# Row-half scores for the heads of 16, and a seven-block second product in the sparse feed-forward

### Which function is being tuned?

```python
# self-attention of either layer: 32 query heads, 8 key heads, 16 wide, causal
q, k = apply_rope(hidden @ Wq.T), apply_rope(hidden @ Wk.T)
scores = einsum('bhqd,bhkd->bhqk', q, k) / sqrt(16) + causal mask
out = (softmax(scores) @ v) @ Wo.T

# feed-forward of layer 0: in each block of 32 hidden rows only the largest predicted one is used
inter = xf @ c1_w.T @ c2_w.T                       # rank 16
idx = argmax(inter.reshape(tokens, 56, 32), -1) + arange(0, 1792, 32)
h = relu(einsum('bkm,bm->bk', w1[idx], xf))
out = einsum('bk,bkm->bm', h, w2t[idx])
```

### What was edited?

Scores: the head dimension is laid out so that four heads of keys lie in partitions 0 to 63 and four in 64 to 127. Each unit has two causal bf16 products of 512 columns first, and then four products of 64 rows by 256 columns, alternately from the two row halves; Kbd is 256 columns wide. The swapped halves of the rotary turn come from a VectorE shuffle within 32 partitions and no longer from ScalarE copies.

Sparse second product: F4 becomes seven products of 256-wide blocks, each two matmuls of 256 columns, whose operands are blocks of hsel and w2 and sums of them; GpSimd makes four sums of hsel per task and four of w2 per weight set. VectorE adds seven blocks to X and to a held sum, which is added to X three times at the norm. F4 is split into four parts that are placed between the other steps of the next task.

Order: the weight sums of stage 1 are made earlier, the norms of stages 1 and 2 are placed anew, and the first two quarters of stage 3 lie between the parts of the last tasks of stage 2.

```diff
-        s.q, s.kv = self.use("pp", ("act", "dve"), 2)
+        s.q = self.use("pp", ("dve",), 1)[0]
+        s.kv = self.use("pp", ("act", "dve"), 1)[0]
         s.rope = self.ropes
+        s.swap = self.swaps
+        self.swaps += 2
...
-        self.finish_norm()
+        if unit.task.kind != CROSS0 or not unit.task.last_set:
+            self.finish_norm()
...
-            self.after(task)
+            if task.kind != CROSS0:
+                self.after(task)
...
+            if n:
+                self.after(c[n - 1])
...
+        self.after(c[-1])
+        self.feed_forward_0(tasks[2], lambda i: self.quarter(tasks[3][0], i))
...
-            task.f4.ou = self.use("ou", ("dve",), TILES)
+        def f4(task, part):
+            s = self.add("F4", task=task, part=part)
+            s.ou = self.use("ou", ("dve",), 1 if part == 3 else 2)
+            task.d += s.ou
             self.set_done[task.wset] = self.count("ou")
 
         f1(tasks[0])
+        fz(tasks[0])
         for i, task in enumerate(tasks):
-            if i + 1 < len(tasks):
-                f1(tasks[i + 1])
+            following = tasks[i + 1] if i + 1 < len(tasks) else None
+            done = tasks[i - 1] if i else None
+            if following:
+                f1(following)
+            if done:
+                f4(done, 0)
+            if following:
+                fz(following)
+            else:
+                self.turn_norms(0)
+            if done:
+                f4(done, 1)
             f2(task)
-            if i:
-                f4(tasks[i - 1])
+            if not following:
+                before_last(0)
+            if done:
+                f4(done, 2)
             f3(task)
-            if i:
-                self.after(tasks[i - 1])
+            if done:
+                f4(done, 3)
+            if not following:
+                before_last(1)
+            if done:
+                self.after(done)
             self.turn_norms(1)
-        before_last()
-        f4(tasks[-1])
+        for part in range(4):
+            f4(tasks[-1], part)
...
-                pool.tensor_tensor(Kbd[:, r % 2, :].rearrange("p (g k) -> p g k", g=8),
-                                   KT[:, b * SEQ:(b + 1) * SEQ].unsqueeze(1).to_broadcast([P, 8, SEQ]),
-                                   own_head.unsqueeze(2).to_broadcast([P, 8, SEQ]),
+                pool.tensor_tensor(Kbd[:, r % 2, 0:256].rearrange("p (g k) -> p g k", g=4),
+                                   KT[:, b * SEQ:(b + 1) * SEQ].unsqueeze(1).to_broadcast([P, 4, SEQ]),
+                                   own_head.unsqueeze(2).to_broadcast([P, 4, SEQ]),
...
+                if st.kind == "F1" and st.task.group == 0:
+                    task = st.task
+                    w2 = ffn_weights(wslot(task.wset))[1]
+                    b11, b12, b21, b22 = (w2[:, c, h:h + 256] for c in range(2) for h in (0, 256))
+                    t = w2_sums(task.wset)
+                    pool.wait_ge(s_w[task.wset % 2], loaded[task.wset])
+                    pool.tensor_tensor(t[:, 0, :], b12, b11, ALU.subtract).then_inc(s_wsum, 1)
+                    pool.tensor_tensor(t[:, 2, :], b22, b12, ALU.subtract).then_inc(s_wsum, 1)
+                    pool.wait_ge(s_wsum, 4 * task.sub + 1)
+                    pool.tensor_tensor(t[:, 1, :], b22, t[:, 0, :], ALU.subtract).then_inc(s_wsum, 1)
+                    pool.wait_ge(s_wsum, 4 * task.sub + 3)
+                    pool.tensor_tensor(t[:, 3, :], b21, t[:, 1, :], ALU.subtract).then_inc(s_wsum, 1)
+                if st.kind == "F3":
+                    task = st.task
+                    a11, a21, a12, a22 = (hsel[:, task.n % 2, c, h:h + 256] for c in range(2) for h in (0, 256))
+                    t = hsel_sums[:, task.n % 2]
+                    pool.wait_ge(by_dve["sc"], st.sc[0].dve)
+                    if task.n >= 2:
+                        pool.wait_ge(full["ou"], ffn_tasks[task.n - 2].d[-1].n + 1)
+                    pool.tensor_tensor(t[:, 2, :], a11, a21, ALU.subtract).then_inc(s_hsum, 1)
+                    pool.wait_ge(by_dve["sc"], st.sc[1].dve)
+                    pool.tensor_tensor(t[:, 0, :], a21, a22, ALU.add).then_inc(s_hsum, 1)
+                    pool.wait_ge(s_hsum, 4 * task.n + 2)
+                    pool.tensor_tensor(t[:, 1, :], t[:, 0, :], a11, ALU.subtract).then_inc(s_hsum, 1)
+                    pool.wait_ge(s_hsum, 4 * task.n + 3)
+                    pool.tensor_tensor(t[:, 3, :], a12, t[:, 1, :], ALU.subtract).then_inc(s_hsum, 1)
...
-                    act.wait_ge(full["pp"], st.q.n + 1)
-                    swap_halves(st.rope, st.q, 512).then_inc(by_act["pp"], 1)
                     act.wait_ge(full["pp"], st.kv.n + 1)
-                    swap_halves(st.rope + 1, st.kv, P)
...
+            other_half = [lane ^ 16 for lane in range(32)]
...
-                    dve.wait_ge(by_act["pp"], st.q.act)
+                    dve.wait_ge(full["pp"], st.q.n + 1)
+                    if st.rope >= 2:
+                        dve.wait_ge(s_rope, st.rope - 1)
+                    dve.stream_shuffle(SW[:, st.rope % 2, :], ps[:, :], other_half).then_inc(s_swap, 1)
...
+                    if st.rope >= 1:
+                        dve.wait_ge(s_rope, st.rope)
+                    dve.stream_shuffle(SW[:, (st.rope + 1) % 2, 0:P], ps[:, 0:P], other_half).then_inc(s_swap, 1)
...
+                    parts = (held, held, lower[:, :, 0:256], upper[:, :, 256:512], upper[:, :, 256:512],
+                             upper[:, :, 0:256], lower[:, :, 256:512])
+                    for k, u in enumerate(st.ou, 2 * st.part):
+                        dst = parts[k]
+                        dve.wait_ge(full["ou"], u.n + 1)
+                        if k in (1, 4):
+                            dve.wait_ge(by_dve["ou"], u.dve - 1)
+                        src = blocked(bank("ou", u)[:, :], 2)
+                        if k == 0 and task.sub == 0:
+                            dve.tensor_copy(dst, src).then_inc(by_dve["ou"], 1)
+                        else:
+                            dve.tensor_tensor(dst, dst, src, ALU.add).then_inc(by_dve["ou"], 1)
...
+                    if st.stage == 2:
+                        at = st.group * TILES
+                        held = cross_sum[:, st.group, :].rearrange("p (i n) -> p i n", i=2)
+                        for t, h in ((0, 256), (2, 0), (2, 256)):
+                            dst = X[:, at + t:at + t + 2, h:h + 256]
+                            dve.tensor_tensor(dst, dst, held, ALU.add).then_inc(s_xsum, 1)
+                        dve.wait_ge(s_xsum, 3 * (st.group + 1))
...
+                    if task.kind == HD16:
+                        pe.wait_ge(s_cb, 2)
+                        ps = [take("sc", u) for u in st.sc]
+                        for x in range(2):
+                            pe.matmul(ps[x][:, :], ident_h[:, :],
+                                      causal_b[:, :].unsqueeze(1).to_broadcast([P, 8, SEQ]),
+                                      start=True, stop=True)
+                        pe.wait_ge(s_kbd, unit.kbd + 1)
+                        for i in range(2):
+                            for x in range(2):
+                                rows = slice(64 * x, 64 * x + 64)
+                                ins = pe.matmul(ps[x][:, i * 256:(i + 1) * 256], QT[rows, unit.i, 2 * i:2 * i + 2, :],
+                                                Kbd[rows, unit.kbd % 2, 0:256], start=False, stop=True,
+                                                skip_group_check=True)
+                                if i:
+                                    ins.then_inc(full["sc"], 1)
+                        continue
                     for i, u in enumerate(st.sc):
                         ps = take("sc", u)
-                        if task.kind == HD16:
-                            pe.wait_ge(s_kbd, unit.kbd + 1)
-                            pe.wait_ge(s_cb, 2)
-                            b = unit.i
-                            pe.matmul(ps[:, :], QT[:, b, 2 * i:2 * i + 2, :],
-                                      Kbd[:, unit.kbd % 2, :], start=True, stop=False)
-                            ins = pe.matmul(ps[:, :], ident_h[:, :],
-                                            causal_b[:, :].unsqueeze(1).to_broadcast([P, 8, SEQ]),
-                                            start=False, stop=True)
...
-                    for i, u in enumerate(st.ou):
+                    pe.wait_ge(s_hsum, 4 * task.n + 4)
+                    pe.wait_ge(s_wsum, 4 * task.sub + 4)
+                    t, s, h = w2_sums(task.wset), hsel_sums[:, task.n % 2], hsel[:, task.n % 2]
+                    pairs = ((h[:, 0, 0:256], w2[:, 0, 0:256]), (s[:, 1, :], t[:, 1, :]),
+                             (h[:, 1, 0:256], w2[:, 1, 0:256]), (s[:, 2, :], t[:, 2, :]),
+                             (s[:, 0, :], t[:, 0, :]), (h[:, 1, 256:512], t[:, 3, :]),
+                             (s[:, 3, :], w2[:, 1, 256:512]))
```

(111 more changed lines are left out.)

2 lines of the change are left out of this document (removed).

### Where does the old version spend its time?

How to read it: one execution, slowest core, us unless ns; L and a number is a source line. 1 busy time by engine, 2 the same in 40 slices (tenths; PEclk the granted TensorE clock), 3 DMA queues, 4 the chain that set the end, 5 groups by cost and what they waited for, 6 DMA issues and landing times. The chain is left out here.

```text
span 3740.1 us, 40798 instructions
## 1 busy us (share of the span) xinstructions
PE 3619.9 (97%) x15261; PEld 2155.8 (58%) x15288; DVE 2145.9 (57%) x3441; ACT 955.5 (26%) x1950; POOL 992.5 (27%) x877
## 2 busy tenths in 40 slices
PE   7999999999999999999999899999999999999998
PEld 5665667667667667654444566565666654444443
DVE  5775444444444444544444667655453457999995
ACT  3443222222222222221011255333222222000000
POOL 4554443444344343400000355311110110000000
PEclk9999999999999999999999999999999999999999
DMA  4001000000000000100000100011000000111111
GB/s 179 29 1 40 1 29 1 29 1 29 29 1 29 1 29 1 34 15 12 23 12 18 43 12 1 7 44 33 12 27 1 6 6 17 34 34 34 34 29 45
DMA packets 83583, 89.88 MB, mean 24 GB/s; under 512 B 28320, under 2 KB 59424, under 8 KB 82752
## 3 DMA queue, kind: packets, MB, share of 16 engines
q1 hardware_dynamic: 83392, 87.28, 7.6%
HBM read 83.07 MB, written 4.19 MB: 23 GB/s over the span
## 5 line engine op out<-in xcount | busy, mean ns | idle before, releaser
L1439 PE MATMUL pp<-HT,W 128*128 128x512 f32 (+2 forms) x3904 | 1329.3, 493 | 40.0 <-DMA HT<-x_T 13.9
L1439 PEld LDWEIGHTS pp<-HT,W 128*128 128x128 f32 (+1 forms) x3904 | 629.4, 190 | 626.2 <-issue 606.1
L922 POOL TENSOR_TENSOR E<-E,small 128x512 f32<-128x512 f32 x256 | 264.8, 1056 | 1100.6 <-DVE small L1190 1100.6
L1439 PE MATMUL ou<-W,OT 128*128 128x512 f32 x896 | 405.3, 596 | 9.9 <-DVE X L1348 9.2
L1348 DVE TENSOR_TENSOR X<-X,ou 128x512 f32<-128x512 f32 x320 | 217.1, 683 | 179.8 <-PE ou L1439 179.6
L894 POOL TENSOR_TENSOR SW<-SW,AUX 128x512 f32<-128x512 f32 x160 | 210.4, 1315 | 405.4 <-ACT SW L971 405.3
L970 ACT ACTIVATE SW<-pp 64x512 f32<-64x512 f32 x224 | 123.0, 549 | 727.6 <-PE pp L1439 720.4
L1439 PEld LDWEIGHTS ou<-W,OT 128*128 128x128 f32 x896 | 163.0, 190 | 205.3 <-issue 169.9
L1439 PEld LDWEIGHTS pp<-W,HT 128*128 128x128 f32 x2304 | 267.3, 192 | 17.5 <-issue 15.3
L1439 PE MATMUL pp<-W,HT 128*128 128x128 f32 (+1 forms) x2304 | 269.9, 275 | 0.2 <-DVE QT L1239 0.2
L976 ACT ACTIVATE E<-E 128x512 f32<-128x512 f32 x256 | 156.0, 627 | 408.9 <-DVE E L1290 407.8
(11 more groups left out here) (129 smaller groups left out, 4685.7 us busy)
## 6 DMA issues: line engine op xcount, KB each, us to landing
W<-cross_q SPq DMA_DIRECT2D x8, 1024.0 KB, 5.6
W<-cross_o SPq DMA_DIRECT2D x8, 1024.0 KB, 8.6
HT<-x_T SPq DMA_DIRECT2D x4, 1024.0 KB, 11.8
X<-x_tok SPq DMA_DIRECT2D x4, 1024.0 KB, 15.6
HT<-ctx_T SPq DMA_DIRECT2D x4, 1024.0 KB, 15.9
HT<-ctx_T SPq DMA_DIRECT2D x16, 256.0 KB, 4.9
out<-X SPq DMA_DIRECT2D x4, 1024.0 KB, 4.3
W<-w1T SPq DMA_DIRECT2D x7, 512.0 KB, 4.0
```

Source lines behind the costliest of these rows:

```text
L922: pool.tensor_tensor(e3, e3, rinv[:, n % 4, 0:blocks].unsqueeze(2).to_broadcast([P, blocks, 512 // blocks]), ALU.mult).then_inc(s_prob, 1)
L1439: ins = pe.matmul(ps, lhsT, rhs, start=i == 0, stop=i == len(pairs) - 1)
```

### How long did it take before?

| what | value |
| --- | --- |
| median time of 3 runs | 3742.63 us |
| the profiled execution's own time | 3741.92 us |
| its span | 3740.1 us |
| busy: TensorE, weight loads, VectorE, ScalarE, GpSimd | 97%, 58%, 57%, 26%, 27% of the span |
| granted TensorE clock over the span | 0.995 of full speed |
| one VectorE pass from PSUM, 128x512 (line 1290) | 692 ns |
| one GpSimd pass, 128x512 (line 922) | 1056 ns |

### What happened to the run time?

New time over old: 0.9862, so faster.

The changed kernel takes 3690.61 us (median of 4 runs, 3687.24 to 3693.16) where the kernel before takes 3742.77 us (4 runs): a ratio of 0.9862, 95% interval 0.985 to 0.9875, or 52 us less. The forecast was 3672 us, 71 us less.

A forecast was written before the change was run, and what follows sets the result against it. The prediction took TensorE to bound the kernel in both places where the change acts. Its terms, 65 + 13 + 10 - 17 = 71 us off, gave 3672 us, with 3648 to 3702 us to hold 8 times in 10.

The forecast's parts named there:

- the 17 us set against them: Stages 0, 2 and 3: allowance for VectorE's shuffles and adds, softmax chains and GpSimd's chain of sums, 17 us off the gain.
- the scores cost 2.92 us a unit and will cost 1.91, so 65 us are saved: Score products of stages 0 and 3: 187.1 us over 64 units falls to 122.3 us, about 65 us saved.
- The two row halves do overlap: New key products of the scores: 512 instructions of 64x256 take 73.5 us, 144 ns each, because the halves overlap.
- VectorE stands near 90% in the self-attention stages, and softmax chains will show: Stage 3: with TensorE shorter, VectorE stands near 90% and softmax chains show; part of a 17 us allowance.
- 13 us are saved in the second product, and the chain of sums is covered: Stage 2: second product falls from 198.7 to 186 us, 13 us saved; the next first product covers GpSimd's sums.
- The stop of 3 us that the prediction feared in each of 28 tasks: Stage 2: uncovered chain VectorE, GpSimd, F4 stops TensorE; with VectorE bounding stages 0 and 3, about 3750 us; slower 0.04.
- the order gives about 10 us, at the start of stage 3 and at the norms: Start of stage 3, norms of stages 1 and 2: moved quarters and norms give back about 10 us of TensorE idle.

### Why was the prediction right in direction and range, and 19 us too hopeful?

The direction and the range (3648 to 3702 us) held; the sum behind 3672 us did not, since its largest term was mis-sized. The main cause of the 52 us is in three parts: the scores in row halves, with the shuffle for the copies, give 26 us by themselves (3742.2 to 3716.4 us with that part alone), the new order of stage 1 gives 12 us (3703.0 us with it undone, 3690.6 us with it), and the seven-block second product gives 5 us net (3695.4 us with eight products again). The other 9 us belong to the rest of the order and to how the parts meet; they were not separated. That the total came so near is in part luck: the scores gave 23 us less than forecast and the losses, 16 and 13 us, came to more than the 17 us set against them, but the second product's gain and the order gave more.

- **Step: "the scores cost 2.92 us a unit and will cost 1.91, so 65 us are saved." This failed.** The price was a group's busy time divided by its count, the rule given with the profile before; it doesn't hold where groups of two forms alternate and their lengths overlap. From start to start a unit cost 2.26 us and now costs 1.61 us, which is 42 us. Issuing the old products twice made the kernel 127 us longer, where the busy times of the two groups grew by 177 us. The Trainium skill (Perfetto Trace Analysis, section Tensor Engine Instruction (MATMUL, LD_WEIGHTS)) says that the profiler computes a matmul's end from the size of the instruction and does not observe it; the trace agrees, with a causal product shown as 0.38 us and its successor starting 0.22 us after it.
- **The two row halves do overlap, as forecast.** Eight instructions of 64x256 go by in 1.07 us, 0.13 us each, where one of 128x256 takes 0.22 us (four in 0.86 us, 1801.86 to 1802.72). In the trace's records they start in pairs, one from each half: at 2202.260 and 2202.267 us, then at 2202.476 and 2202.483. The Trainium skill (TensorEngine Tiling (Array Packing), Key Properties) states that different tiles can load weights and multiply in parallel; the trace agrees.
- **Step: "VectorE stands near 90% in the self-attention stages, and softmax chains will show." The chains show; the share was lower.** VectorE is busy for 77.4 of 100 us inside stage 3 (2200 to 2300 us), where it was 75.7 before, and for 86.3 of 103 us late in stage 0 (187 to 290 us). With the scores alone, 26 of the 42 us came through. TensorE's wait for the bank that VectorE reads rose from 0.9 to 9.9 us and that for GpSimd's scaled exponentials from 2.6 to 6.0 us; all its idle time rose by 9 us, and the rest of the missing 16 us is not accounted for. The new form takes both score banks before its first product, where the old one took them one after the other; how much of the 9.9 us comes from that no run tests. The shuffles, 737 and 299 ns a quarter, put 33 us on VectorE; ScalarE's copies no longer stop it.
- **Step: "13 us are saved in the second product, and the chain of sums is covered." More was saved in the body, and the cover fails at its end.** In the steady part a task went from 15.92 to 15.14 us (start of its predictor product to the next one's: 1802.56 to 1818.48 us before), and the body lost 19.8 us. The forecast took 237 ns for a short instruction, again busy time by count; the seven products of a task take 6.45 us from start to start (230 ns an instruction) and the eight took 7.14, which is 19 us over 28 tasks. The stop of 3 us that the prediction feared in each of 28 tasks came once: at the end of the stage there is no next first product to cover the four GpSimd sums, and TensorE stands for 3.52 us. Then the held sums (9 adds in this passage, 6.5 us) and norms fill VectorE, busy for 60.4 of 72 us, and TensorE stops for 6.28 us at an output bank. With eight products again the first stop is gone, the second is 1.79 us, that stretch is 13.1 us shorter and the body 18.8 us longer. So 19 us gained and 13 lost. Three more stops there, of 2.92, 2.65 and 3.17 us, are not the second product's: they are 2.92, 2.07 and 3.16 us with eight products and 2.92, 2.05 and 3.17 us with the scores part alone, and were 0.48, 2.37 and 0.88 us before.
- **The clock adds to it.** Over those 72 us the granted clock averages 0.83, and 0.95 with eight products. In the 5 us with the longest stop it was 0.57, and from 2080 to 2085 us it was 0.50, the lower of TensorE's two levels (1.2 GHz of 2.4): matmuls that otherwise take 1.03 us for four are shown with 2.05 us behind the stops.
- **Step: "the order gives about 10 us, at the start of stage 3 and at the norms." Half right.** Stage 1 alone gave 12 us, and the waits say where: with its old order TensorE's waits at the projections, in the steps in which GpSimd has the weight sums in front of the rotary work, are 12.1 us instead of 5.8, and a wait of 3.9 us behind the norm's second half is back. The quarters among the last second products gave nothing that shows: putting them back made the kernel 2.3 us shorter, less than its runs scatter. Moving one norm's statistics behind the last second product took the 6.28 us stop down to 0.86 us, and the stops at the next scores and values grew by 4.8 us, while one behind them fell by 1.6; the kernel was 3.3 us shorter. That points to VectorE's work in the passage as a whole, more than to the place of any one piece.

What stays open: how the 13 us split. By the traces TensorE's idle time in that stretch is 30.9 us against 21.2 with eight products, which is 9.7 of the 13.1 us, and the two stops above make 8.0 of these; the rest is longer busy time, with the slower clock in it. The chain of sums, the held adds and the clock were not taken away one by one, nor was the shuffle measured apart from the row halves.

### What carries over to other kernels?

Price a matmul by the distance from its start to the next start in the timeline, not by the busy time of its group, when groups of different forms alternate: here the column showed 2.92 us where 2.26 were spent. When a cheaper form needs sums made by other engines, look at the stage's last step, where nothing follows to cover them: here the passage behind it gave back 13 of the 19 us won. Before putting a stop down to a part of the change, look whether it stands in the run without that part: three of the five stops here did. Work moved onto an engine that was busy for three quarters of a stage came back as waits at the hand-overs.

### What did the runs show of the hardware that was not expected?

- Float32 matmuls of 64 rows by 256 columns, alternating between the row halves, start in pairs 6 to 7 ns apart and go by at 0.13 us an instruction, even straight behind the bf16 product that starts the same bank (2201.94 to 2203.01 us).
- VectorE's shuffle from PSUM takes 737 ns for 128x512, near the 692 ns of an ordinary pass of that size.
- Three held adds of the same shape took 1.89 us at 2039.44 us, 2.75 us at 2063.47 us and 1.90 us at 2084.63 us; no run here separates why.
